# Two layers with routed adapters: the order of the last chain's products, gated rows and output tiles

## What was changed

It reorders instructions and adds or removes none. In the first chain the S4 product goes ahead of second_of(1). In the second chain last_first(2), S3 and spread(3) go ahead of the first output tiles, A22 and last_first(5) ahead of last_second(3). VectorE makes gated row 3 right after gated row 2, and add_v22(1) right after add_v4(1), ahead of x3_tile(1). ScalarE takes the copy after S3 ahead of the high part of gated row 3.

```diff
@@ scalar @@
             take_v2(1)
+            take_v3(1)
             split_gh(3)
-            take_v3(1)
@@ vector @@
             gated(2)
+            gated(3)
             x3_tile(0)
             add_v4(1)
+            add_v22(1)
             x3_tile(1)
-            gated(3)
             x3_tile(2)
-            add_v22(1)
             for t in range(3, HALVES * KD):
                 x3_tile(t)
@@ tensor @@
             second_of(0)
             pe.wait_ge(v3_taken, 1)
             v_product(0, 0, A22, *of_u(T4), False)
-            second_of(1)
             pe.wait_ge(v4_done, 1)
             v_product(0, 3, S4, *of_x(2, 1), False)
+            second_of(1)
             last_first(0)
...
             v_product(1, 0, S2, *of_u(T2), False).then_inc(v2_done, 1)
+            last_first(2)
+            pe.wait_ge(v2_taken, 2)
+            v_product(1, 0, S3, *of_u(T3), False).then_inc(v3_done, 1)
+            spread(3)
             pe.wait_ge(gh_lo, 3)
             pe.wait_ge(vw_lo, KD + 1)
             last_second(0)
             last_second(1)
-            spread(3)
-            last_first(2)
             last_second(2)
-            pe.wait_ge(v2_taken, 2)
-            v_product(1, 0, S3, *of_u(T3), False).then_inc(v3_done, 1)
+            pe.wait_ge(v3_taken, 2)
+            v_product(1, 0, A22, *of_u(T4), False)
+            last_first(5)
             pe.wait_ge(gh_lo, 4)
             last_second(3)
             last_second(4)
-            pe.wait_ge(v3_taken, 2)
-            v_product(1, 0, A22, *of_u(T4), False)
-            last_first(5)
             last_second(5)
```

## What the kernel has to compute

```python
# first part: base product plus two of eight rank-16 adapters, chosen per token
logits = x @ Wr.T + 5 * onehot(language_id)
y = x @ W.T + 2 * sum_e gates[e] * (x @ A[e].T) @ B[e].T      # gates: softmax of the top 2
# second part, on y
logits2 = y @ W_router.T
z = y @ W_base.T + b_base + 2 * sum_e w[e] * (y @ A2[e].T) @ B2[e].T
out = x + z
```

## Where the time went without the edit

| what | value |
|---|---|
| time, median of 3 runs (lowest to highest) | 303.89 us (303.81 to 304.4) |
| profiled execution: its own time / its span | 303.7 us / 301.9 us |
| TensorE busy, whole span | 98% |
| VectorE, ScalarE busy | 68%, 50% |
| TensorE, 279 to 290 us | 10.09 of 11.00 us |
| TensorE clock granted | 1.00 of 2.4 GHz, whole span |
| back-to-back matmuls of 512 columns, start to start | 0.23 us (283.65 to 283.88) |
| the first two after the idle time ending at 284.77 | 0.34 us (to 285.11) |
| S3 of the second chain, last matmul's start | 289.21 us |
| last matmul starts; last x3_tile ends | 298.16 us; 299.33 us |
| store of an output tile (256 KB), issue to landing | 2.1 us |

### One profiled run, no edit

The page is one execution under the profiler, slowest core; times in us unless marked ns, Lnnn a source line. Parts: engine busy times, 40 slices in busy tenths (PEclk is TensorE's granted clock), DMA queues, the critical chain, the costliest instruction groups (busy, mean ns, idle before and its releaser), DMA issues.

```text
span 301.9 us, 4224 instructions
## 1 busy us (share of the span) xinstructions
PE 296.0 (98%) x1388; PEld 244.3 (81%) x1388; DVE 205.7 (68%) x396; ACT 151.2 (50%) x271; POOL 8.6 (3%) x21
## 2 busy tenths in 40 slices
PE   8999999999999999999999999999999999999995
PEld 6798887888888888888888878788889986887774
DVE  1599899736657584866656468856768879649762
ACT  4479957515465645556364545644606675041210
POOL 1400000000000000000000000000000000000000
PEclk9999999999999999999999999999999999999999
DMA  6826533423130404031013667300000000000042
GB/s 205 259 68 178 183 97 76 123 79 104 37 122 19 128 13 132 10 122 36 17 37 124 236 230 262 124 0 2 0 0 2 0 1 2 0 0 0 3 174 104
DMA packets 13575, 24.97 MB, mean 83 GB/s; under 512 B 2994, under 2 KB 6466, under 8 KB 13170
## 3 DMA queue, kind: packets, MB, share of 16 engines
q1 hardware_dynamic: 12722, 22.37, 22.4%
q0 software_dynamic: 832, 2.34, 3.2%
HBM read 21.42 MB, written 2.10 MB: 78 GB/s over the span
## 4 chain that ended last, share of the span: by engine, by line
PE 86%; DVE 7%; ACT 3%; issue 2%; POOL 0%; DVEq 0%; ACTq 0%; POOLq 0%
PE bank L1195 22%; PE bank L1196 22%; PE bank L1197 22%; PE bank L1437 4%; PE bank L1215 3%; PE bank L1438 2%; PE bank L1301 2%; PE bank L1268 2%; PE bank L1267 2%; DVE act L840 1%; DVE XF L1159 1%; PE bank L1310 1%; PE bank L1449 1%; ACT GHH L384 1%; DVE gh L1151 1%
## 5 line engine op out<-in xcount | busy, mean ns | idle before, releaser
L1195 PE MATMUL bank<-PH,WSH 128*128 128x512 f32 x88 | 34.7, 394 | 0.2 <-ACT bank L384 0.2
L1196 PE MATMUL bank<-PL,WSH 128*128 128x512 f32 x88 | 34.5, 392 | 0.0
L1197 PE MATMUL bank<-PH,WSL 128*128 128x512 f32 x88 | 34.3, 390 | 0.0
L1195 PE MATMUL bank<-TXH,WSH 128*128 128x512 f32 x64 | 25.0, 391 | 0.0
L1196 PE MATMUL bank<-TXL,WSH 128*128 128x512 f32 x64 | 25.0, 391 | 0.0
L1197 PE MATMUL bank<-TXH,WSL 128*128 128x512 f32 x64 | 24.9, 389 | 0.0
L1195 PEld LDWEIGHTS bank<-PH,WSH 128*128 128x128 f32 x88 | 16.6, 188 | 3.9 <-ACT bank L384 0.6
L1197 PEld LDWEIGHTS bank<-PH,WSL 128*128 128x128 f32 x88 | 16.5, 188 | 3.6
L447 ACT ACTIVATE sil<-bank 128x512 f32<-128x512 f32 x22 | 12.8, 594 | 12.1 <-PE bank L1215 12.1
L1196 PEld LDWEIGHTS bank<-PL,WSH 128*128 128x128 f32 x88 | 16.6, 188 | 2.7
L384 ACT ACTIVATE A0H<-act 128x512 fp32r<-128x512 f32 x11 | 6.9, 630 | 22.5 <-DVE act L849 21.0
(11 more groups left out here) (235 smaller groups left out, 756.7 us busy)
## 6 DMA issues: line engine op xcount, KB each, us to landing
wd_raw<-in_w_dn SPq DMA_DIRECT2D x22, 256.0 KB, 2.9
w_raw<-in_w_gu SPq DMA_DIRECT2D x9, 512.0 KB, 3.5
out_t<-XF SPq DMA_DIRECT2D x8, 256.0 KB, 2.1
v_raw<-in_l_v SPq DMA_DIRECT2D x1, 1792.0 KB, 8.2
s_raw<-in_l_s SPq DMA_DIRECT2D x1, 1536.0 KB, 6.6
b_raw<-in_b_gu SPq DMA_DIRECT2D x88, 16.0 KB, 1.6
BGU<-BGU POOLq DMA_DIRECT2D x9, 128.0 KB, 2.2
XF<-in_x SPq DMA_DIRECT2D x4, 256.0 KB, 5.0
```

What stands on the lines that cost most here:

```text
L1195: nc.tensor.matmul(bank, wh, mh, start=start, stop=False, skip_group_check=True)
L1196: nc.tensor.matmul(bank, wh, ml, start=False, stop=False, skip_group_check=True)
L1197: return nc.tensor.matmul(bank, wl, mh, start=False, stop=stop, skip_group_check=True)
```

## Forecast, written ahead of the run

TensorE was taken to bound the last stage; two holes of 0.66 and 0.65 us plus 0.1 restart, less 0.2 still idle, gave a 1.2 us gain and 302.7 us, range 302.3 to 303.3.

## Measured

The kernel needs nearly the same time, 0.27% less.

The changed kernel takes 302.89 us (median; 302.83 to 303.66), the kernel before 303.93 us in the same comparison (303.81 to 304.42). The ratio is 0.9973 with a 95% interval of 0.9963 to 0.9984: 1.04 us less by the medians, 0.5 to 1.1 us by the interval, and clear of no change.

A forecast was written before the change was run, and what follows sets the result against it.

The forecast's parts named there:

- What bounds the stage: Last stage: TensorE bounds it, matmuls starting 0.23 us apart; VectorE and ScalarE matter only where TensorE lacks independent products.
- The second hole: Second chain, after S3: TensorE idles 0.65 us before last_second(3), waiting for gated row 3; the change closes it.
- The first hole: Second chain, after S2: TensorE idles 0.66 us for gated row 2; last_first(2) fills it, 0.2 us idle remain before S3.
- The sum: Total gain forecast for the change: 0.66 + 0.65 + 0.1 - 0.2 = 1.2 us.
- Gated row 3 early enough: Second chain, VectorE: gated row 3 starts at 287.0, takes about 2.1 us, is done near 289.1, 1.8 us early.
- The exchange in the first chain: First chain: removes about 0.2 us idle before second_of(1), but the second chain still waits for the logits; at most 0.1 us.
- The stores: Kernel's end: six 256 KB stores come about 0.7 us apart, estimated 0.68 us each; backlog just cleared before the last.
- The way to a slower time that was named: Kernel's end: bunched stores take 2.1 us each in turn, eight ending at 306.7, 4.8 us later; 308.7 us; chance slower 0.03.

## Afterwards

### Why the prediction was right

The main cause, shown by the runs: TensorE no longer stands idle for the two gated rows of the second chain. Gated row 3 is worth 0.77 us of this and gated row 2 the other 0.47. From the copy after the first chain's S2 to the last output tile the profile shortened by 1.24 us (34.16 to 32.92; this stretch is called the stage below), and the time fell by 1.04 us (303.93 to 302.89). The prediction was 1.2 us and 302.7 us, with a range of 302.3 to 303.3.

- **What bounds the stage.** It was said that TensorE, with matmuls 0.23 us apart, sets the end, and that other engines count only where it runs out of work. With VectorE's old order under TensorE's new one a wait of 1.11 us for gated row 3 came back, and the time was that of the kernel before (303.90 against 303.93 us). Holes on TensorE counted one for one, each with its restart (after a wait the first two matmuls start 0.33 to 0.34 us apart instead of 0.23), to within 0.06 us. Closing a hole of 0.65 us with VectorE's order alone shortened the stage of before by 0.77 us. Beside the changed kernel, putting A22 and last_first(5) back behind the fifth output tile opened 0.35 us and cost 0.49, VectorE's old order opened 1.11 and cost 1.26, and ScalarE's old order opened 0.05 and cost 0.21; with 0.1 for the restart each time the holes give 0.75, 0.46, 1.22 and 0.15 us.
- **The second hole, a wait for gated row 3 after S3, 0.65 us and 0.1 of restart.** Right. With only VectorE making gated row 3 ahead of the output tiles the stage shortened by 0.77 us; TensorE's order wasn't needed for it. Of 1.24 us this is the larger part.
- **The first hole, a wait for gated row 2 after S2, 0.66 us, of which 0.2 stay.** Right. last_first(2) covers it, then S3 waits 0.17 us for ScalarE's copy of the bank. It brings the other 0.47 us. Its restart isn't gained, since S3 restarts slowly too (0.33 us between its first two matmuls). The sum left this restart out of the gain, but the moments it gave for the steps behind S3 lack it: gated row 3 was said to be done near 289.1 and was done at 289.28 on the clock of before.
- **Gated row 3 early enough.** It was placed at 1.8 us ahead of its use; it was 1.74 us ahead. The later place of last_second(3) supplies all of that margin: with A22 and last_first(5) behind it again, a hole of 0.35 us came back.
- **The exchange in the first chain, at most 0.1 us, mostly nothing.** Right, and it is nothing: undone, the stage took the same 32.92 us. With the exchange TensorE has no hole before second_of(1), but a longer wait for VectorE's read of the logits later, 0.44 us on the weight load where it was 0.17, and a hole of 0.18 us there that was none. The weight load that the changed kernel has at that place:

```profile
279.30 0.19 PEld L1195 LDWEIGHTS bank<-PH,MSH 128*128 128x128 f32 x1 [0.44 <-DVE logit L1117]
```

  The second chain starts 0.1 us earlier (279.30 less 1.21 is 278.09, against 278.19) and loses it to the slow restart: S2's last matmul starts at 283.90 on the clock of before, where it was 283.88.
- **The stores.** It was said that bunched stores of an estimated 0.68 us each are cleared just before the last. Landing took 2.2 us in the median and 2.4 at most (2.1 and 2.2 before), and the last tile to the end of the span 3.3 us both times. The margin was larger than forecast: the queue stood empty for about 1.6 us ahead of the last store. The way to a slower time that was named, stores one after the other at 2.1 us each, is ruled out.
- **Where the median and the sum differ.** 1.04 us against 1.24 us, and the interval of the ratio, 0.5 to 1.1 us, ends just short of the profile's 1.24. The scatter in the kernel's start is large enough for it: the same code came to the start of the stage between 264.42 and 264.87 us in six profiles and at 265.63 us in the seventh. With the exchange undone and the stage unchanged at 32.92 us, the time was 302.73 us and the interval 0.9 to 1.9 us, which holds 1.24. That the 0.2 us are scatter is argued from this and not shown by a run of its own.

The order of ScalarE, which the prediction took over without pricing it, matters by 0.21 us in the profile: put back, A22 waits a little for the copy after S3.

### What to carry to other kernels

Look for holes on the bounding engine by the distance between starts, and add about 0.1 us for the restart; if an independent product is at hand, it fills the hole at once. Before moving it, write down when each of the other engines, in its own order, will make what the next step needs: here the reorder of TensorE and ScalarE gained nothing because VectorE stood waiting for a tile that had moved back. And see what ends the wait after the one that is filled; a hole that is moved in front of another wait (the first chain here) brings nothing.

### What the runs showed of the hardware

**A restart costs time of its own.** After idle time on TensorE the first two matmuls of 512 columns start 0.33 to 0.34 us apart, where 0.23 is usual, in all seven profiles and at a full granted clock. A hole thus costs 0.1 us more than its length. The Trainium skill, TensorE: Matmul & The Clock Gate, section "Step-by-step: what each phase is for", says that the drain of one matmul overlaps the fill of the next only in a stream, and that an isolated one pays for it. No run here separates drain from issue, and the rows point to the weight load instead.

While matmuls follow one another, the load (PEld) for a matmul starts about 0.22 us ahead of it. After a wait for an operand it starts within 0.01 us of its matmul. The shorter its lead, the longer the distance to the next matmul: with a lead of 0.00 us it is 0.34 (284.77 in the kernel before), with 0.07 it is 0.27 (the first chain's exchange undone), with 0.10 it is 0.24 (278.19 in the kernel before). The rows of the middle case:

```profile
278.22 0.19 PEld L1195 LDWEIGHTS bank<-PH,MSH 128*128 128x128 f32 x1 [0.19 <-DVE logit L1117]
278.29 0.43 PE L1195 MATMUL bank<-PH,MSH 128*128 128x512 f32 x1
278.56 0.40 PE L1196 MATMUL bank<-PL,MSH 128*128 128x512 f32 x1
```

The same 0.33 us stands behind eight small matmuls with no wait recorded, where the load leads by 0.03 us (270.66 and 270.69 in the kernel before). So the 0.1 us looks like the part of the first weight load that no matmul hides. This is argued from the rows; no run moved a load alone.

**Stores of 256 KB run close to 400 GB/s.** In the changed kernel six tiles are made 0.66 us apart (six in 4.03 us, the last of them 0.75 us long). The DMA view of 291 to 302 us, in 40 slices, busy tenths and GB/s:

```profile
DMA  0002991000009999999999999940000006970000
GB/s 0 0 0 82 432 395 45 0 0 0 0 30 372 410 387 395 387 425 387 380 432 373 410 402 387 395 149 0 0 0 0 0 0 268 387 298 0 0 0 0
```

For nearly 4 us (14 slices) the DMA engines are at least 90% busy at 372 to 432 GB/s, 396 on average, and they clear what VectorE makes as it is made. The Trainium skill, DMA: Bandwidth & Descriptors, section "Specifications", gives 435 GB/s for the fabric and about 358 GB/s as a core's limit at the HBM, half of a stack's 716. These stores come near the first with their 396 on average and pass the second, with one core at work; there the measurement decides.
